# Float-layer score operands: selected by 0/1 products on TensorE and laid in SBUF, instead of a trip through DRAM

## The chip, the cores and the metric

The kernel runs on one core of a Trainium2 chip. The metric is the device time of one execution in microseconds; lower is better. The profile is that of one execution.

## The reference, cut to what matters

The input x is 2 batches of 512 rows of 128 numbers; a context of 2 x 77 rows goes with it. Four blocks follow one another, each with attention over the whole batch row: block 0 has quantised self-attention (a1), quantised cross-attention (a2) and a gated MLP (ff0). Block 1 (L1) is float cross-attention, block 2 is causal self-attention (SA), cross-attention (CA) and an MLP (ff2), block 3 (L3) is causal cross-attention with 8 heads of 16; the others have 16 heads of 8. The four float attentions compute what matters here:

```
q, k, v = x @ Wq (+bq), kv @ Wk (+bk), kv @ Wv (+bv), split into H heads of 128/H
scores  = q . k (per head), masked above the diagonal where causal, scaled
out     = softmax(scores) @ v, heads joined
```

All is float32.

## The kernel before

**Exact scores from bfloat16.** The float layers split each float32 query and key into three bfloat16 parts: `high` (ScalarE, out of PSUM), then `low`, `middle` and `lower` (VectorE). A score is then the sum of six products of parts, so one head's operand has six blocks of 8 (or 16) rows. The six are stacked over the partitions, and one bfloat16 product of 96 rows gives the score: QS for queries (the buffer BIG), KS for keys, both [partition, batch, head, position].

**The way of the parts (before).** Part p of a query or key lies in PARTS as [128 dims, positions], with a head's dims spread over partitions. `Sync.part` writes each part to a DRAM buffer, `Sync.stack` reads it back in three runs of blocks (RUNS), now with the block's dims on the partitions and the heads side by side. For each of the four layers and two batches that is three writes and three reads for the queries and as many for the keys. All DMAs are issued by SyncE in one order of its own; `stack` waits until the previous layer's `tile` steps of the same batch no longer read the buffer.

**Attention of a float layer.** Heads go in groups of four. For each group: `rows` (TensorE, query rows by keys) and `row_max` (VectorE) give the negated maxima; `shift`, `shift_turn`, `shift_take` turn them into two rows of bfloat16 parts, and `shift_stack`, a DMA, puts them under the queries (rows 96 and 97, against ones in KS). `tile` (TensorE) computes the shifted scores with keys on the partitions, `tile_exp` (ScalarE) the exponentials, `sum` (TensorE) the product with the values, `group` and `return` and `divided` bring the rows back. Self-attention has four key tiles, cross-attention one of 77 keys.

**The order.** A planner (class `Plan`) in the file lists every step with its engine, an assumed cost and landing time, what it comes after and which PSUM banks it takes. It simulates a list schedule, whose priorities are the path to the end plus a table of hand-searched numbers (BONUS). The result is the order of each engine's instructions and the place in PSUM. Each engine runs its list strictly in order. Where the plan sees TensorE without work for 0.7 us or more, it puts in dummy products (`fill`, L959), which keep the engine busy. There are two pairs of banks (P0, P1), two half banks (H0, H1, together also a pair), and MB and PV.

**Names and lines.** `part` L877, `stack` L899, `shift_stack` L906, `high` L1619 and L1621, `low` L1420, `middle` L1432, `lower` L1439, `rows` L1147 (mask L1151), `row_max` L1475, L1479, L1482, `tile` L1179 (mask L1182), `tile_exp` L1659, `sum` L1198, MLP products L1090, L1092, `root` L1694 (GpSimd), the quantised layer's maxima L1343.

Of the kernel before, what the change touches and what calls it, by code (L numbers as in the profile page):

```python
# [28 lines left out]
P = 128  # L29
# [15 lines left out]
PARTS_ORDER = {"q": (0, 1, 2), "k": (2, 1, 0)}  # L45
RUNS = ((5, 0, 2, 1), (3, 0, 1, 2), (0, 0, 0, 3))
BLOCKS = 6
GROUP = 4
SHIFT_ROW = 96
# [86 lines left out]
for L_ in FLOAT_LAYERS:  # L136
    L_.row_steps = ([(0, 0)] if L_.self_attention else []) + [(c, p) for c in range(L_.self_attention, L_.chunks)
                                                             for p in range(2)]
    L_.tile_steps = [(k, p) for k in range(L_.key_tiles) for p in range(2) if (k, p) != (3, 1)]
# [7 lines left out]
PROJECTS = [(w, "a1", b) for b in range(B) for w in "kqv"] + [(w, "a2", b) for w in "kvq" for b in range(B)]  # L147
UNIT_STEPS = ("scores", "max", "exp", "recip", "factor", "round", "rest", "ptrans", "pttake", "pv")
# [12 lines left out]
    ('', 'sa_o', 0): -7, ('', 'sa_o', 1): 9, ('', 'sa_x', 0): 222, ('', 'sa_x', 1): 96, (0, 'ca', 0): -178,  # L161
# [1642 lines left out]
```

## Time and profile before

| | before |
|---|---|
| time, median of 3 runs | 521.39 us (518.12 to 523.13) |
| profiled execution | 521.01 us, span 519.2 us |
| mean granted TensorE clock | 0.938 of full speed |
| busy: TensorE | 429.3 us (83%) |
| busy: VectorE | 363.7 us (70%) |
| busy: ScalarE | 300.8 us (58%) |
| busy: GpSimd | 171.6 us (33%) |
| DMA | 27.96 MB, 15189 packets |

The quantised block ends around 205 us. L1 runs to about 275 us, SA to 395, CA to 450, ff2 and L3 to the end. TensorE's time includes the dummy products. A share of busy time is a mean over stages; what sets the end of each stage is read from the waits there. Durations of the rows are from the profiled execution.

### The profile page before, as it was taken

Reading aid. Unit: us, or ns where it says so; the run is one execution under the profiler, and the core shown is the slowest. Engines: PE = TensorE matmul, PEld = TensorE weight load, DVE = VectorE, ACT = ScalarE, POOL = GpSimd, SP = SyncE. Lnnn points to the kernel's source line nnn. Section 1 sums busy time; section 2 is a strip of 40 time slices with the busy share of each in tenths; the row PEclk is TensorE's granted clock in tenths of the full one; section 3 lists DMA queues with packets and bytes.
Section 4 is the critical chain, followed back from the end, with each engine's and each line's share of the span. In section 5 each row is a group of like instructions: output and inputs, shape, how many; then the busy total and the mean of one; then the engine's idle time right before and its main releaser. Section 6 shows DMA issues by size and latency. Waiting matters only on the chain.

```text
span 519.2 us, 11568 instructions
## 1 busy us (share of the span) xinstructions
PE 429.3 (83%) x4098; PEld 280.8 (54%) x4098; DVE 363.7 (70%) x868; ACT 300.8 (58%) x810; POOL 171.6 (33%) x335
## 2 busy tenths in 40 slices
PE   5978788878788779998896499999996779998793
PEld 4645455555456565663544255665665535567561
DVE  4899999999988686463565298983145625696374
ACT  2897989888999995228290016258851237500422
POOL 1378888888887886200000000000000000120000
PEclk9999999999999999999799599999999658999867
DMA  7798000000000000214007226000005120004301
GB/s 235 258 360 195 7 16 9 9 1 2 2 3 1 3 3 1 61 32 95 3 11 129 44 62 124 3 3 2 5 13 106 43 53 8 17 10 91 93 3 40
DMA packets 15189, 27.96 MB, mean 54 GB/s; under 512 B 5594, under 2 KB 12778, under 8 KB 13994
## 3 DMA queue, kind: packets, MB, share of 16 engines
q1 hardware_dynamic: 15132, 27.22, 20.6%
q8 instruction: 33, 0.54, 0.5%
q14 instruction: 24, 0.20, 0.1%
HBM read 21.89 MB, written 4.81 MB: 51 GB/s over the span
## 4 chain that ended last, share of the span: by engine, by line
PE 30%; DVE 10%; DMA 8%; issue 8%; POOL 6%; ACT 3%; SPq 1%; POOLq 0%; DVEq 0%; ACTq 0%
PE PVb L1198 6%; POOL SCRATCH L1735 5%; PE PAIR L1147 4%; PE PAIR L1179 4%; DVE NM L1479 4%; DMA k_parts_sa<-PARTS 2%; DMA BIG<-MT 2%; PE MBb L1105 1%; PE PAIR L1092 1%; PE PAIR L1210 1%; DMA BIG<-q_parts_ca 1%; ACT SCRATCH L1659 1%; PE PAIR L959 1%; PE MBb L1210 1%; DMA BIG<-q_parts_sa 1%
## 5 line engine op out<-in xcount | busy, mean ns | idle before, releaser
L1735 POOL TENSOR_SCALAR SCRATCH<-EB,RW 128x512 f16<-128x512 f32 (+1 forms) x224 | 122.9, 549 | 18.8 <-PE PAIR L1043 0.9
L1589 ACT ACTIVATE EB<-PAIR,NM 128x512 f32<-128x512 f32 (+1 forms) x256 | 126.2, 508 | 4.0 <-ACT NM L1577 0.7
L1694 POOL TENSOR_TENSOR RS<-VE,HALF 128x4 f32<-128x4 f32 x16 | 16.6, 1036 | 298.3 <-DVE VE L1263 179.5
L1343 DVE TENSOR_REDUCE MX<-PAIR 128x2 f32<-128x1024 f32 x64 | 77.5, 1212 | 1.5 <-PE PAIR L1022 1.2
L1147 PE MATMUL PAIR<-KS,BIG 96*128 96x77 bf16 (+4 forms) x422 | 48.5, 255 | 29.9 <-DMA KS<-k_parts_sa 11.6
L959 PE MATMUL PAIR<-MASK,IDB 128*128 128x256 bf16 x453 | 60.9, 281 | 4.9 <-DMA MASK<-in_masks_c 4.9
L1043 PE MATMUL PAIR<-IDH,SCRATCH 128*128 128x128 f16 (+1 forms) x640 | 49.3, 220 | 11.1 <-POOL SCRATCH L1735 5.9
L1378 DVE TENSOR_SCALAR SCRATCH<-PAIR 128x1024 bf16<-128x1024 f16 (+1 forms) x80 | 54.3, 680 | 4.5 <-PE PAIR L1043 4.3
L1479 DVE TENSOR_REDUCE NM<-PAIR 128x2 f32<-128x1024 f32 (+2 forms) x43 | 40.3, 981 | 22.1 <-PE PAIR L1151 22.0
L1147 PEld LDWEIGHTS PAIR<-KS,BIG 96*128 96x128 bf16 x422 | 29.3, 114 | 48.4 <-issue 24.8
L1482 DVE TENSOR_REDUCE NM<-PAIR 128x8 f32<-128x616 f32 x40 | 30.4, 794 | 35.6 <-PE PAIR L1147 35.4
L1179 PE MATMUL PAIR<-BIG,KS 98*77 98x512 bf16 (+4 forms) x186 | 49.4, 353 | 5.8 <-DMA BIG<-MT 2.8
L1589 ACT ACTIVATION_READ_ACCUMULATOR EB<-PAIR,NM 128x1 f32 x256 | 52.5, 205 | 0.0
L959 PEld LDWEIGHTS PAIR<-MASK,IDB 128*128 128x128 bf16 x453 | 44.0, 101 | 13.6 <-DMA MASK<-in_masks_c 4.9
L1043 PEld LDWEIGHTS PAIR<-IDH,SCRATCH 128*128 128x128 f16 (+1 forms) x640 | 37.0, 101 | 21.3 <-POOL SCRATCH L1735 19.4
L1659 ACT ACTIVATE EB<-PAIR 77x1024 f32<-77x1024 f32 (+3 forms) x45 | 38.0, 900 | 16.4 <-PE PAIR L1179 9.7
L1022 PE MATMUL PAIR<-BIG,SCRATCH 128*128 128x512 bf16 x128 | 43.2, 382 | 4.2 <-ACT EB L1589 2.3
L1659 ACT ACTIVATE SCRATCH<-PAIR 77x1024 f32<-77x1024 f32 (+3 forms) x44 | 37.6, 907 | 9.4 <-PE PAIR L1182 8.9
L1552 ACT COPY HT<-MBb 128x512 f32<-128x512 f32 x15 | 8.8, 590 | 52.8 <-PE MBb L976 52.8
L1665 ACT COPY OP<-PVb 128x512 f32<-128x512 f32 x28 | 16.3, 584 | 35.6 <-PE PVb L1198 35.6
L1062 PE MATMUL PVb<-SCRATCH 128*128 128x8 bf16 x512 | 22.5, 168 | 13.6 <-DVE SCRATCH L1378 13.6
L1062 PEld LDWEIGHTS PVb<-SCRATCH 128*128 128x128 bf16 x512 | 17.8, 97 | 28.8 <-DVE SCRATCH L1378 28.4
(153 smaller groups left out, 754.7 us busy)
## 6 DMA issues: line engine op xcount, KB each, us to landing
BIG<-in_zeros_c SPq DMA_DIRECT2D x1, 2048.0 KB, 8.4
V<-in_v_c SPq DMA_DIRECT2D x1, 2048.0 KB
BIG<-in_zeros_c SPq DMA_DIRECT2D x1, 1792.0 KB, 8.5
KS<-in_zeros_c SPq DMA_DIRECT2D x1, 1536.0 KB
q_parts_l<-PARTS SPq DMA_DIRECT2D x12, 128.0 KB, 1.7
BIG<-q_parts_l SPq DMA_DIRECT2D x4, 384.0 KB
Rrows<-in_rows SPq DMA_DIRECT2D x1, 1024.0 KB, 11.7
BIG<-q_parts_l SPq DMA_DIRECT2D x4, 256.0 KB
```

The costliest lines, as they stand in the source:

```text
L959: pe.matmul(bank[:, 0:2 * P], IDB[:, :], MASK[:, :, :], start=True, stop=True)
L1022: ins = pe.matmul(pair_of(("scores", g))[:, i, :], q, KBD[:, b, heads[i], :], start=True, stop=True)
L1043: last = pe.transpose(th[0:L.key_rows, m * P:(m + 1) * P], PQ[:, g % NR, i, j * width:(j + 1) * width], IDH[:, :])
L1062: last = pe.matmul(o, ptv[:, c:c + P], VI[:, b, j, h * DH0:(h + 1) * DH0], start=(j == 0), stop=(j == QT - 1))
L1147: last = pe.matmul(out, QS[0:SHIFT_ROW, b, h, t * P:(t + 1) * P], keys_of(L, b)[0:SHIFT_ROW, h, 0:n], start=True, stop=not masked)
L1179: last = pe.matmul(out, keys_of(L, b)[0:r, h, k * P:k * P + kn], QS[0:r, b, h, lo:SEQ], start=True, stop=not L.causal)
L1343: ins = dve.tensor_reduce(MX[:, g % NR, 0:2], banks[:, :, :], AX_X, ALU.max)
L1378: dve.tensor_scalar(PT[0:kn, g % 2, :], half_of(("ptrans", g))[0:kn].bitcast(F16), ROUND_HALF + 255.0, ROUND_HALF, ALU.min, ALU.subtract). ...
L1479: ins = dve.tensor_reduce(NM[:, b, i % 2, heads, c], src[:, :, 0:(c + 1) * P], AX_X, ALU.max, negate=True)
L1589: ins = act.activation(E[:, r, bank, at:at + L.keys], banks[:, bank, at:at + L.keys], ACT.Exp, bias=NM0[:, r, i:i + 1], scale=Scalar.scale ...
L1659: act.activation(dst, src, ACT.Exp, scale=L.scale).then_inc(*tile_exp_ready.tick((name, b, i, k, p)))
L1735: ins = pool.tensor_scalar(PQ[:, r, bank, at:at + L.keys], E[:, r, bank, at:at + L.keys], RW[:, r, i:i + 1], ROUND_HALF, ALU.mult, ALU.add)
```

## The change

The parts stay on the chip. A new TensorE step `select` multiplies PARTS by a constant matrix of zeros and ones (`selectors`, SEL), which picks each head's dims and puts them on the rows of its blocks. It works on 32 dims at a time: four heads of 8 or two of 16. A half `hf` of the dims has two such quarters (m), each with a bank of its own, and a slot `s`. For queries of the 16-head layers a result has two heads: the even one on rows 0 to 47, the odd one on rows 64 to 111. The products of the three parts are added up in PSUM. Then `lay`, on ScalarE or VectorE as LAY_ENGINE says, copies the result to QS or KS. Queries and self-attention keys have four such steps, keys of 77 two.

Since two heads share a column of QS, the keys of one must be zero on the other's rows: a new GpSimd step `clear` zeroes all of KS at the start, and the keys are laid in two copies, even heads and odd heads. The products have 112 rows instead of 96. The shift rows are now four (112 to 115), with ones and zeros in KS; L3 needs two DMAs for its shift. The load of zeros into KS goes, and the selectors are loaded when the first batch's quantised scores are done, into the part of BIG that batch 0's queries no longer need. The weights need not be reordered any more. BONUS is a new table, so the whole plan has another order.

```diff
-PARTS_ORDER = {"q": (0, 1, 2), "k": (2, 1, 0)}
-RUNS = ((5, 0, 2, 1), (3, 0, 1, 2), (0, 0, 0, 3))
+BLOCK_PARTS = {"q": (0, 1, 2, 0, 1, 0), "k": (2, 1, 0, 1, 0, 0)}
-SHIFT_ROW = 96
+SHIFT_ROW = 112
...
+LAY_ENGINE = {("q", True, 0, 0): "ACT", ("q", True, 0, 1): "DVE", ("q", True, 1, 0): "ACT", ("q", True, 1, 1): "ACT",
+              ("k", True, 0, 0): "ACT", ("k", True, 0, 1): "DVE", ("k", True, 1, 0): "ACT", ("k", True, 1, 1): "DVE",
+              ("k", False, 0, 0): "ACT", ("k", False, 1, 0): "DVE"}
...
+        for b in range(B):
+            self.step("POOL", ("clear", b), b, 2.6, [])
+        self.steps["load", 4]["after"] += [("clear", b) for b in range(B)]
+        self.step("SP", ("load", 5), 0, 0.6, [("scores", BASE["a1", 0] + len(A1.units) - 1)], landing=6.0)
...
-        for part, source in enumerate(("high", "middle", "lower")):
-            self.step("SP", ("part",) + key + (part,), b, 0.58, [(source,) + key], landing=1.80)
-        for part in range(3):
-            self.step("SP", ("stack",) + key + (part,), b, 0.38,
-                      [("part",) + key + (part,)] + after, landing=2.3 if n < P else 3.0)
-        self.parts_left[w] = [("part",) + key + (part,) for part in range(3)]
+        for hf, s in L.lays[w]:
+            self.step("PE", ("select",) + key + (hf, s), b, 0.85 if n == SEQ else 0.60,
+                      [("lower",) + key, ("load", 5)], take="pair")
+            engine = LAY_ENGINE[w, n == SEQ, hf, s]
+            halves = 2 if w == "k" and L is not L3 else 1
+            cols = 2 * SEQ if n == SEQ else 4 * CTX
+            self.step(engine, ("lay",) + key + (hf, s), b,
+                      halves * (0.14 + 0.00074 * cols if engine == "ACT" else 0.12 + 0.00104 * cols),
+                      [("select",) + key + (hf, s)] + after, give=("select",) + key + (hf, s))
...
+        def laid_from(w, name, b, hf, s):
+
+            L, pair = LAYERS[name], pair_of(("select", w, name, b, hf, s))
+            if w == "q":
+                dst = QS[0:SHIFT_ROW, b, 4 * hf:4 * hf + 4, :].rearrange("p (m s) c -> p m s c", s=2)[:, :, s, :]
+                return [(dst, pair[0:SHIFT_ROW])]
...
+            for odd, rows in ((0, slice(0, 64)), (1, slice(64, SHIFT_ROW))):
+                heads = KS[rows, b, 8 * hf:8 * hf + 8, 0:L.keys].rearrange("p (m s x) c -> p m s x c", m=2, s=2)[
+                    :, :, :, odd, :]
+                if L.self_attention:
+                    found.append((heads[:, :, s, :], pair[rows]))
...
-            def part(w, name, b, part):
...
-            def stack(w, name, b, run):
...
+            def select(w, name, b, hf, s):
...
+                for slot in [s] if n == SEQ else range(2):
+                    at = 0 if n == SEQ else slot * n
+                    for part in range(3):
...
+                        for m in range(2):
+                            rows = slice(32 * (2 * hf + m), 32 * (2 * hf + m + 1))
+                            last = pe.matmul(banks[0:SHIFT_ROW, m, at:at + n], selector(L, w, slot, part)[rows],
+                                             PARTS[rows, i, part, 0:n], start=(part == 0), stop=(part == 2))
+                last.then_inc(*selected.tick((w, name, b, hf, s)))
...
-                        last = pe.matmul(out, QS[0:SHIFT_ROW, b, h, t * P:(t + 1) * P],
-                                         keys_of(L, b)[0:SHIFT_ROW, h, 0:n], start=True, stop=not masked)
+                        last = pe.matmul(out, QS[0:SHIFT_ROW, b, column_of(L, h), t * P:(t + 1) * P],
+                                         KS[0:SHIFT_ROW, b, h, 0:n], start=True, stop=not masked)
...
+            def lay(*step):
+
+                keys_free(nc.vector, *step)
+                for dst, src in laid_from(*step):
+                    ins = nc.vector.tensor_copy(dst, src)
+                ins.then_inc(*laid_by_vector.tick(step))
...
+            def clear(b):
+
+                nc.gpsimd.memset(KS[:, b, :, :].rearrange("p h c -> p (h c)").bitcast(F32), 0.0).then_inc(
+                    *cleared.tick(b))
```

`keys_free` waits for the `select` step and then, as `stack` did, for the previous layer's tiles of the batch. `rows` waits for the lays of its own half of the heads only.

## Rows read from the trace of the kernel before

**Rows 1.** Busy time by stretch: PE, PEld, DVE, ACT, POOL, then clock, DMA, GB/s.

```profile
0.00:205.00 205.00, 165.05 (x1835) 108.73 (x1835) 180.94 (x390) 172.36 (x621) 155.96 (x321) 1.00 0.23 70
295.00:340.00 45.00, 41.70 (x390) 27.01 (x389) 40.86 (x59) 15.82 (x24) 0.00 (x0) 0.97 0.26 55
340.00:380.00 40.00, 38.96 (x428) 24.66 (x426) 16.09 (x37) 29.01 (x47) 0.00 (x0) 1.00 0.04 7
```

**Rows 2.** The same view for line 959 (fillers) on TensorE alone: busy, clock, DMA.

```profile
295.00:380.00 85.00, 4.30 (x29) 0.98 0.15 32
205.00:519.20 314.20, 43.22 (x331) 0.90 0.20 43
```

**Rows 3.** Chain of waits around SA's first row products: start us, us, what.

```profile
275.54 0.69 DVE PARTS L1439
277.17 10.93 DMA k_parts_sa<-PARTS
288.16 4.84 DMA KS<-k_parts_sa
293.05 0.61 PE PAIR L1147
```

**Rows 4.** Timeline of VectorE, the last split step (start us, us, instruction): CA, L3, L3.

```profile
392.37 0.69 DVE L1439 TENSOR_TENSOR PARTS<-REM,PARTS 128x512 bf16<-128x512 f32 x1
...
470.60 0.69 DVE L1439 TENSOR_TENSOR PARTS<-REM,PARTS 128x512 bf16<-128x512 f32 x1
...
485.38 0.69 DVE L1439 TENSOR_TENSOR PARTS<-REM,PARTS 128x512 bf16<-128x512 f32 x1
```

**Rows 5.** Timeline of TensorE, first row products of L1, CA, CA, L3, L3.

```profile
247.95 0.44 PE L1147 MATMUL PAIR<-KS,BIG 96*128 96x77 bf16 x8 [2.25 <-issue]
...
404.18 1.72 PE L1147 MATMUL PAIR<-KS,BIG 96*128 96x77 bf16 x24 [5.45 <-DMA BIG<-q_parts_ca]
...
422.08 1.20 PE L1147 MATMUL PAIR<-KS,BIG 96*128 96x77 bf16 x16 [2.97 <-issue]
...
478.57 0.20 PE L1147 MATMUL PAIR<-KS,BIG 96*128 96x77 bf16 x1 [2.25 <-issue]
...
493.67 0.22 PE L1147 MATMUL PAIR<-KS,BIG 96*128 96x77 bf16 x1 [2.46 <-issue]
```

**Rows 6.** Chain of waits, a shift copy in CA.

```profile
413.84 2.17 DMA BIG<-MT
```

**Rows 7.** Busy time by stretch, as rows 1, where the clock was low.

```profile
250.00:255.00 5.00, 5.00 (x31) 2.01 (x24) 2.68 (x8) 1.06 (x2) 0.00 (x0) 0.53 0.00 0
400.00:410.00 10.00, 5.82 (x48) 4.30 (x49) 4.14 (x8) 0.58 (x1) 0.00 (x0) 0.52 0.18 42
420.00:430.00 10.00, 7.92 (x55) 4.52 (x56) 4.20 (x10) 3.45 (x5) 0.00 (x0) 0.50 0.01 2
495.00:500.00 5.00, 4.87 (x39) 2.81 (x38) 3.94 (x10) 0.75 (x2) 0.00 (x0) 0.50 0.00 0
```

**Rows 8.** Timeline of TensorE: full and narrow float32 products of 512 columns.

```profile
219.79 1.02 PE L1092 MATMUL PAIR<-HT,W 128*128 128x512 f32 x2
...
425.48 1.94 PE L1198 MATMUL PVb<-EB,V 77*32 77x512 f32 x8
...
434.45 1.06 PE L1198 MATMUL PVb<-EB,V 77*32 77x512 f32 x8
```

**Rows 9.** Timeline of TensorE: two neighbouring bfloat16 products of 512 columns.

```profile
316.15 0.38 PE L1147 MATMUL PAIR<-KS,BIG 96*128 96x512 bf16 x1
316.43 0.38 PE L1147 MATMUL PAIR<-KS,BIG 96*128 96x512 bf16 x1
```

**Rows 10.** Groups by line and shape: count, busy us, mean ns, idle before.

```profile
L1343 DVE TENSOR_REDUCE MX<-PAIR 128x2 f32<-128x1024 f32 x64 | 77.5, 1212 | 1.5 <-PE PAIR L1022 1.2
L1659 ACT ACTIVATE EB<-PAIR 77x1024 f32<-77x1024 f32 x20 | 19.4, 1016 | 11.4 <-PE PAIR L1179 9.7 <-PE PAIR L1182 1.6
```

**Rows 11.** Timeline of GpSimd at the start.

```profile
5.33 1.02 POOL L1694 TENSOR_TENSOR RS<-VE,HALF 128x4 f32<-128x4 f32 x1 [4.44 <-DVE VE L1265]
```

More of the change, by code:

```diff
@@ L138 @@
                                                              for p in range(2)]
+    L_.lays = {w: [(hf, s) for hf in range(2) for s in range(2 if w == "q" or L_.self_attention else 1)] for w in "qk"}
+    L_.half = (lambda i: i // 2) if L_.H == H0 else (lambda i: i)
     L_.tile_steps = [(k, p) for k in range(L_.key_tiles) for p in range(2) if (k, p) != (3, 1)]
@@ L399, in split @@
         self.step("DVE", ("lower",) + key, b, 0.12 + 0.62 * n / SEQ, [("middle",) + key])
-        after = [("load", 4)]
-        if L is not L1:
-            after += self.tiles(BEFORE[L.name], b)
-        elif w == "q":
+        after = [("load", 5)] if L is L1 else self.tiles(BEFORE[L.name], b)
+        if L is L1 and w == "q":
             after.append(("scores", BASE["a1", b] + len(A1.units) - 1))
-        for part, source in enumerate(("high", "middle", "lower")):
-            self.step("SP", ("part",) + key + (part,), b, 0.58, [(source,) + key], landing=1.80)
-        for part in range(3):
-            self.step("SP", ("stack",) + key + (part,), b, 0.38,
-                      [("part",) + key + (part,)] + after, landing=2.3 if n < P else 3.0)
-        self.parts_left[w] = [("part",) + key + (part,) for part in range(3)]
+        for hf, s in L.lays[w]:
[7 more added lines that the diff above has]
+                      [("select",) + key + (hf, s)] + after, give=("select",) + key + (hf, s))
+        self.parts_left[w] = [("select",) + key + step for step in L.lays[w]]
     def tiles(self, L, b):
@@ L436, in group @@
                       (0.107 * c + 0.225) * heads / 2 if sa else 0.38 if L.causal else 0.30,
-                      [("stack", w, L.name, b, run) for w in "qk" for run in range(3)] + [older and ("shift",) + older],
+                      [("lay", w, L.name, b) + step for w in "qk" for step in L.lays[w] if step[0] == L.half(i)]
+                      + [older and ("shift",) + older],
                       take="bank" if sa and c < 2 else "pair")
@@ L690, in build @@
         MB = psum("MBb", [P, SEQ])
-        parts_dram = {(w, L.name, b): nc.dram_tensor(f"{w}_parts_{L.name}_{b}", [3, L.dh, L.H, SEQ if w == "q" else L.keys],
-                                                   BF16).ap()
-                      for w in "qk" for L in FLOAT_LAYERS for b in range(B)}
         loaded_x = [signal(f"loaded_x{b}") for b in range(B)]
@@ L789, in pair_of, with column_of, last_of @@
             return BANKS[("P0", "P1", "H0").index(PLAN.place[key][0])]
-        def keys_of(L, b):
-            flat = KS[:, b, :, :].rearrange("p h c -> p (h c)")
-            return flat[:, 0:L.H * L.keys].rearrange("p (h c) -> p h c", h=L.H)
+        def column_of(L, h):
+            return h // 2 if L.H == H0 else h
+        def last_of(signal, events):
+            return max([signal.at(e) for e in events], key=lambda r: r[1])
         def half_of(key):
@@ L927, in build @@
             read = {p: [] for p in ("MB", "PV", "P0", "P1", "H0", "H1")}
-            loaded = {}
+            by_bank = {}
             seen = {}
@@ L1129, in kv @@
                 last.then_inc(*projected.tick(("v", name, b)))
+            def select(w, name, b, hf, s):
+                pe, L, key = nc.tensor, LAYERS[name], ("select", w, name, b, hf, s)
+                n = SEQ if w == "q" else L.keys
+                banks, i = pair_of(key), "qk".index(w)
+                Tensor.first("selectors", loaded_selectors.at("all"))
+                Tensor.claim(PLAN.place[key], (laid_by_scalar if LAY_ENGINE[w, n == SEQ, hf, s] == "ACT" else
+                                               laid_by_vector).at((w, name, b, hf, s)))
+                for slot in [s] if n == SEQ else range(2):
+                    at = 0 if n == SEQ else slot * n
+                    for part in range(3):
+                        if part:
+                            Tensor.first((w, name, b, part), parts_ready.at((w, name, b, part)))
+                        else:
+                            Tensor.first((w, name, b, part), high_ready.at((w, name, b)))
+                        for m in range(2):
+                            rows = slice(32 * (2 * hf + m), 32 * (2 * hf + m + 1))
+                            last = pe.matmul(banks[0:SHIFT_ROW, m, at:at + n], selector(L, w, slot, part)[rows],
+                                             PARTS[rows, i, part, 0:n], start=(part == 0), stop=(part == 2))
+                last.then_inc(*selected.tick((w, name, b, hf, s)))
+                selected.tick((w, name, b), 0)
             def rows(name, b, i, c, p):
@@ L1135, in rows @@
                 Tensor.first("masks", loaded_masks.at("all"))
-                Tensor.first((name, b, "rows"), stacked["k", b].at(name), stacked["q", b].at(name))
+                half = L.half(i)
+                for w in "kq":
+                    for engine, laid in (("ACT", laid_by_scalar), ("DVE", laid_by_vector)):
+                        events = [(w, name, b, *step) for step in L.lays[w]
+                                  if step[0] == half and LAY_ENGINE[(w, w == "q" or L.self_attention) + step] == engine]
+                        if events:
+                            Tensor.first((name, b, "rows", w, half, engine), last_of(laid, events))
                 Tensor.claim(PLAN.place[key], row_maxima_ready.at((name, b, i, c, p)))
@@ L1178, in tile @@
                         out = pair_of(key)[0:kn, m, lo:SEQ]
-                    last = pe.matmul(out, keys_of(L, b)[0:r, h, k * P:k * P + kn], QS[0:r, b, h, lo:SEQ],
-                                     start=True, stop=not L.causal)
+                    last = pe.matmul(out, KS[0:r, b, h, k * P:k * P + kn],
+                                     QS[0:r, b, column_of(L, h), lo:SEQ], start=True, stop=not L.causal)
                     if L.causal:
@@ L1623, in high, with lay @@
                 Scalar.parts_left[w] = name, b
+            def lay(*step):
+                keys_free(nc.scalar, *step)
+                for dst, src in laid_from(*step):
+                    ins = nc.scalar.copy(dst, src)
+                ins.then_inc(*laid_by_scalar.tick(step))
             def shift_take(name, b, i):
@@ L1782 @@
     head_mask = (r[:, None] // DH0 == np.arange(H0)[None]).astype(np.float32)
+    ones = np.zeros((2 * SHIFT_PARTS, B, H0, SEQ), bf)
+    selectors = np.zeros((D, 2, 2, 2, 3, SHIFT_ROW), bf)
+    for m in range(2):
+        ones[SHIFT_PARTS * m:SHIFT_PARTS * (m + 1), :, m::2] = 1.0
+    for dim in range(D):
+        for i, w in enumerate("qk"):
+            for block, part in enumerate(BLOCK_PARTS[w]):
+                h, d = dim % 32 // DH0, dim % DH0
+                selectors[dim, 0, i, h // 2, part, 64 * (h % 2) + DH0 * block + d] = 1.0
+                selectors[dim, 1, i, dim % 32 // L3.dh, part, L3.dh * block + dim % L3.dh] = 1.0
+    ones, selectors = ones.reshape(2 * SHIFT_PARTS, -1), selectors.reshape(D, -1)
     v = np.zeros((B * QT * H0, PAD), np.float32)
```

143 lines of the change are left out of this document (73 added, 70 removed), and 171 rows, old and new, of the table BONUS.

## The prediction

> **What bounds the kernel now.** I read five views, in this order. First the busy time by stretch. Up to 205 us, where the quantised layer runs, VectorE is busy 180.94 us of 205 [rows 1]; nothing but a few small steps of the change falls there. The float layers follow, and there TensorE carries the work: 80.66 us of the 85 between 295 and 380 us, with VectorE at 40.86 of 45 in the first part of it [rows 1]. So the second self-attention layer (SA) is nearly full on two engines, and what is added there will be felt. TensorE's time also holds fillers, the plan's own dummy products: 43.22 us after 205 us, but only 4.30 us between 295 and 380 [rows 2]. Many fillers mark a stretch in which TensorE waits.
>
> Second, the chain of waits. For SA, batch 0, the last piece of the keys is begun by VectorE at 275.54; the chain then holds 10.93 us for its write to DRAM, 4.84 us for the read back, and the first row product at 293.05 [rows 3]. This is the longest of the holes, since keys and queries of 512 positions are both being copied at the time.
>
> Third, the timelines of VectorE and TensorE, to find the same hole in the other layers: from the end of the last split (`lower`) to the first row product. CA batch 0: 392.37 + 0.69 to 404.18, 11.1 us. L3 batch 0: 471.29 to 478.57, 7.3 us. L3 batch 1: 486.07 to 493.67, 7.6 us [rows 4, 5]. With SA batch 0 (276.23 to 293.05, 16.8 us) [rows 3] this makes 42.8 us in four holes, all between work that depends on each other. In other batches TensorE idles 2.25 us (L1, batch 1) and 2.97 us (CA, batch 1) ahead of its row products [rows 5], and in CA a shift copy lands only 2.17 us after an issue that had queued behind operand copies on SP [rows 6].
>
> Fourth, the granted clock. After each hole it is at its lower level: 0.53, 0.52, 0.50 and 0.50 in four stretches, 30 us long, in which TensorE is busy 23.6 us [rows 7]. The same four float32 products of a head group take 1.94 us there and 1.06 us at 2.4 GHz [rows 8].
>
> **What is removed.** The 48 writes and 48 reads of operands and their issue on SP, and the wait for them. New way from `lower` to the first row product, for queries: two `select` steps of half 0, then the slower of the two `lay` steps, with three handoffs of about 0.1 us. **Select**: six products of 512 columns, in pairs that use different rows of the array and different banks. No row shows such a pair. From above: one after another they cost 6 x 0.28 us (two neighbouring products of 512 columns start 0.28 us apart [rows 9]), 1.68 us. From below: in pairs, 3 x 0.28 = 0.84 us. I take 0.9, since the nearest row supports overlap: eight narrow float32 products of 512 columns (four heads, two entries each) take 1.06 us, as long as the two entries of one full product, 1.02 us [rows 8]. Those share columns, these rows; hence both ends stay in the range. **Lay**: 1024 columns out of PSUM; ScalarE 1.02 us, VectorE 1.21 us by their instructions of that width [rows 10]. Queries: 0.9 + 0.9 + 1.2 + 0.3 = 3.3 us. SA keys need two copies on VectorE, since even and odd heads go to different rows: 1.8 + 2.4 + 0.3 = 4.5 us.
>
> The four holes shrink from 42.8 to 4.5 + 3 x 3.3 = 14.4 us: **-28.4**. L3's shift copy becomes two DMAs, about +0.6 on the last one's path. Of the waits in the other batches (2.25 + 2.97 + about 2) I take **-5**, part of them being due to other work. Clock: at the upper level 23.6 us of lower-level work would shrink by 43% (1 - the mean of 1.06/1.94 and what unequal pieces leave, say 0.57), 10 us. The remaining 3 to 5 us holes and the tail will still lower it at times: half, **-5**.
>
> The Trainium skill (TensorE: Matmul & The Clock Gate, Part 3, The mechanism) says that products on different rows of the array overlap, starting some 4 ns apart; by it a select is at its lower end. No row here shows row tiles. Against the change speaks TensorEngine Tiling (Array Packing), Key Properties: a change of tiling mode drains TensorE. In this trace the narrow products meet full ones without a gap (the chain of waits gives them 0.99 us before the next product), so I add nothing.
>
> **What is added.** 40 large selects (four for each of eight query operands and two SA key operands), 36 us, and 12 small ones at about 0.5, 6 us: 42 us of TensorE. VectorE gets 8 x 1.2 + 4 x 2.4 and about 4 for small keys, 23 us; ScalarE 24 x 1.0 + 4 x 2.0 and small ones, 36 us. The first pair of each half-hole is already counted above. Of the rest:
> - SA, 295 to 380 us: 12 selects, 10.8 us, against 4.3 idle and 4.3 of fillers [rows 1, 2]; VectorE gets 8.5 us (batch 0's second half 2.4, batch 1's 6.1) where it has 4.1 free. **+6**.
> - L1: 8 selects, 7.2 us, among float32 products of the first MLP, with some fillers to take their place: **+3**. CA and L3: second halves and the other batch, **+3** and **+2**; ScalarE and VectorE have room there.
> - Before 205 us: small key steps on a full VectorE, **+1**. Two GpSimd memsets of 4096 float32 a partition stand ahead of the first `root`, which starts at 5.33 and takes 1.02 [rows 11]. No row shows a large memset; they hide if both end before about 6.3. From none of it late to 5 us late, I take **+1**; their cover is the load of x.
> - `lay` waits in order on ScalarE and VectorE where the copy waited on SP; its condition, the previous layer's tiles, is met long before in CA and L3, and at most costs tile exponentials behind it in SA.
>
> Sum: -28.4 - 5 - 5 + 0.6 + 6 + 3 + 3 + 2 + 1 + 1 = -21.8. The profiled execution took 521.0 us (span 519.2 and 1.8 around it), 0.4 below the median of the runs. 521.0 - 21.8 = 499.2; I predict **499 us**.
>
> **Rivals.**
> - *Full relief*: the clock comes back everywhere (-5 more), and fillers give way to the selects, so that additions cost half (-8): 486 us. For it: 43.2 us of fillers. Against: few of them lie in SA.
> - *Given back in SA and L1*: the holes close, but the layers are bound by the sum of TensorE's work and VectorE's maxima; additions reach the path at 30 instead of 16 us: 513 us. For it: rows 1's 80.66 of 85. Against: holes are holes on all engines, and their end moves everything behind them.
> - *Selects run one after another*: each large one costs 0.8 us more. Eight of them lie in the holes (+6), and of the other 32 about 80% are felt (+21): 499 + 27 = 526 us, and slower by over 1% with all of them felt, 531. It breaks even at (22 / 40 + 0.9), some 1.45 us a select. For it: no row shows row pairs. Against: the column pairs [rows 8].
> - *Another order*: the whole plan is ordered anew, and a new wait (a bank pair held by a select, a lay ahead of a maximum) takes the place of the DMA's: 515 to 525, around no change. That the change doesn't do what it says isn't possible: the DRAM buffers are gone.
>
> **Chances.** My forecast 0.46, full relief 0.17, given back 0.19, another order 0.09, one after another 0.09. The predicted time is that of the first. The range takes in the first three: 485 to 514. Faster by over 1% (below 516.2; 1% is about what a measurement can tell here): 0.82. Within 1%: 0.09 (the upper tail of given back, and parts of the last two). Slower: 0.09 (the rest of the last two).
>
> **What the profile after would show.** No DMA of parts; DMA busy share near 0 in the float layers apart from shift copies. From SA's last split to its first row product 4 to 6 us, not 16.8; in L3 3 to 4, not 7.5. Six products of a select in 0.8 to 0.9 us; at 1.6 the serial rival holds. Mean granted clock above 0.96, from 0.938. TensorE's fillers down to 25 us or fewer, and its busy share over 85%. The first stage as long as before, within 3 us. I would be wrong if SA, from its first row product to its last sum, grew by more than 12 us, or if the first `root` started after 9 us.

## The result, and the profile after

| | before | after |
|---|---|---|
| time, median of 4 runs on one chip | 522.26 us (518.12 to 523.41) | 496.04 us (495.22 to 499.55) |
| ratio, 95% interval | | 0.9524 (0.9453 to 0.9596) |
| profiled execution | 521.0 us | 496.4 us, span 494.6 us |
| mean granted TensorE clock | 0.938 | 0.986 |

The changed kernel is 26 us (4.8%) faster; 499 us was predicted, 485 to 514 as the range. From the page of the changed kernel, in the order busy time by engine, clock and DMA share in 40 slices, DMA totals:

```profile
PE 420.7 (85%) x4220; PEld 264.5 (53%) x4242; DVE 388.4 (79%) x894; ACT 335.6 (68%) x852; POOL 182.0 (37%) x337
...
PEclk9999998999999999999999999999999999999987
DMA  6809401000000000000000000000000000000001
...
DMA packets 6834, 14.29 MB, mean 29 GB/s; under 512 B 1956, under 2 KB 5108, under 8 KB 6260
```

After the eighth slice no DMA is seen but small ones until the output is stored in the last slice. The clock is at its upper level but for short stretches, the last two slices among them. VectorE, ScalarE and GpSimd carry more work than before. Busy time by stretch, the columns of [rows 1]; the first three answer to its stretches:

```profile
0.00:205.00 205.00, 158.43 (x1784) 106.75 (x1807) 181.74 (x391) 172.97 (x624) 162.45 (x317) 0.99 0.20 64
...
295.00:340.00 45.00, 43.24 (x426) 26.29 (x423) 35.08 (x65) 30.45 (x44) 1.01 (x1) 1.00 0.01 2
340.00:380.00 40.00, 37.93 (x403) 23.31 (x402) 30.11 (x66) 23.39 (x37) 1.04 (x1) 1.00 0.01 2
380.00:494.60 114.60, 98.03 (x910) 58.95 (x908) 81.35 (x249) 61.33 (x87) 11.70 (x9) 0.96 0.02 7
```

The first stage is much as it was. The fillers (L981 now, same columns as [rows 2]) fell from 43.2 us to 6.76 + 1.81 + 7.22 = 15.8 us:

```profile
205.00:295.00 90.00, 6.76 (x53) 4.97 (x54) 1.00 0.01 2
295.00:380.00 85.00, 1.81 (x14) 0.99 (x11) 1.00 0.01 2
380.00:494.60 114.60, 7.22 (x54) 5.00 (x54) 0.96 0.02 7
```

**The hole of SA, batch 0**, which was 16.8 us [rows 3]. The timeline of all engines, weight loads left out, from the last split step (L1489) to the first row product (L1197):

```profile
276.14 0.68 DVE L1489 TENSOR_TENSOR PARTS<-REM,PARTS 128x512 bf16<-128x512 f32 x1
276.52 0.87 PE L1170 MATMUL PAIR<-PARTS,BIG 32*112 32x512 bf16 x12
...
277.48 1.22 DVE L1500 CAST BIG<-PAIR 112x1024 bf16<-112x1024 f32 x1 [0.66 <-DVE PARTS L1489]
277.50 1.01 ACT L1686 CAST BIG<-PAIR 112x1024 bf16<-112x1024 f32 x1 [0.25 <-PE PAIR L1170]
277.92 1.78 PE L1170 MATMUL PAIR<-PARTS,BIG 32*112 32x512 bf16 x12
...
278.81 2.02 ACT L1686 CAST KS<-PAIR 64x1024 bf16<-64x1024 f32 x2 [0.31 <-PE PAIR L1170]
...
279.74 3.71 DVE L1500 CAST KS<-PAIR 64x1024 bf16<-64x1024 f32 x3 [0.55 <-PE PAIR L1170]
280.21 1.53 PE L1170 MATMUL PAIR<-PARTS,BIG 32*112 32x512 bf16 x12
...
282.67 0.38 PE L1197 MATMUL PAIR<-KS,BIG 112*128 112x512 bf16 x1
```

Selects and lays follow one another, and 276.82 to 282.67 is 5.9 us. In between TensorE has other work too. The other three holes, each the end of L1489 to the first L1197 in the same view: CA, batch 0, 379.89 to 387.49, 7.6 us, with 2.4 us of SA's tile products ahead of the first select and a 2.4 us sum of SA behind it; L3, 453.05 to 457.55, 4.5 us, and 466.18 to 468.97, 2.8 us. Together 20.7 us instead of 42.8. And these 20.7 us are hardly holes any more. The sum lines of the busy time in the four stretches, whole TensorE and then its fillers before, and whole TensorE after (no filler stands there):

```profile
sum 42.82, PE 20.22 PEld 15.46 DVE 14.26 ACT 5.55 POOL 3.12; mean PE 5.06 PEld 3.86 DVE 3.57 ACT 1.39 POOL 0.78
sum 42.82, PE 14.71 PEld 11.95; mean PE 3.68 PEld 2.99
```

```profile
sum 20.74, PE 18.81 PEld 10.07 DVE 10.93 ACT 15.61 POOL 1.26; mean PE 4.70 PEld 2.52 DVE 2.73 ACT 3.90 POOL 0.32
```

Of 42.8 us TensorE did useful work in 5.5; of 20.7 it did in 18.8, selects included. So 37.3 us without work became 1.9. The idle time ahead of the row products shows the same without the choice of four places. Groups by shape, the last part being idle time and what ended it; first the kernel before, then the changed one:

```profile
L1147 PE MATMUL PAIR<-KS,BIG 96*128 96x77 bf16 x320 | 21.8, 229 | 16.3 <-issue 9.9 <-DMA BIG<-q_parts_ca 5.5 <-DVE NM L1482 0.3
L1147 PE MATMUL PAIR<-KS,BIG 96*128 96x512 bf16 x32 | 11.1, 411 | 12.5 <-DMA KS<-k_parts_sa 11.6 <-DMA BIG<-q_parts_sa 0.9
```

```profile
L1197 PE MATMUL PAIR<-KS,BIG 112*128 112x77 bf16 x320 | 17.5, 203 | 3.2 <-DVE BIG L1500 1.0 <-DVE NM L1539 0.9 <-ACT EB L1723 0.4
L1197 PE MATMUL PAIR<-KS,BIG 112*128 112x512 bf16 x32 | 10.4, 381 | 0.8 <-ACT BIG L1686 0.3 <-DVE NM L1536 0.2
...
L1170 PE MATMUL PAIR<-PARTS,BIG 32*112 32x512 bf16 x240 | 29.9, 387 | 2.1 <-DVE BIG L1500 1.2 <-DVE NM L1536 0.4
L1686 ACT CAST BIG<-PAIR 112x1024 bf16<-112x1024 f32 x24 | 23.8, 1015 | 27.6 <-PE PAIR L1170 27.5
L1500 DVE CAST BIG<-PAIR 112x1024 bf16<-112x1024 f32 x8 | 9.8, 1224 | 9.0 <-PE PAIR L1170 8.3 <-DVE PARTS L1489 0.7
```

28.8 us of waiting became 4.0, with another 2.1 ahead of the large selects. A large select costs 29.9 / 40 = 0.75 us of TensorE; the lays have the durations of [rows 10].

**A balance of TensorE after 207 us**, where the float layers begin. The first line of each fence is all of TensorE (busy 263.12 us and so on), the second its fillers alone; before, then after:

```profile
207.00:519.20 312.20, 263.12 (x2252) 171.11 (x2250) 181.01 (x476) 128.49 (x189) 15.66 (x14) 0.90 0.20 44
207.00:519.20 312.20, 43.22 (x331) 32.13 (x331) 0.90 0.20 44
```

```profile
207.00:494.60 287.60, 260.29 (x2411) 156.38 (x2411) 205.61 (x503) 161.91 (x227) 17.96 (x16) 0.98 0.01 4
207.00:494.60 287.60, 15.79 (x119) 10.97 (x119) 0.98 0.01 4
```

Busy less fillers is useful work: 219.9 us before, 244.5 after. The rest, idle or filler, is time without work: 92.3 before, 43.1 after. So the change took 49.2 us without work away and added 24.6 us of useful work; 24.6 is what the span lost. The experiments use this balance. Its weak point is the border at 207 us: another order can move products across it (1921 useful ones are recorded behind it before, 1974 in the run e9 below). Over the whole execution useful work went from 346.0 to 368.0 us and time without work from 173.2 to 126.6.

### The profile page after: what moved, and what is told of

It reads as the page before. It is cut to its first block, busy times and chain, and to the rows that moved or that the text cites. A ratio compares the mean times of both kernels' runs of the same rounds, so it can differ in the third digit from the quotient of the medians.

```text
span 494.6 us, 11867 instructions
## 1 busy us (share of the span) xinstructions
PE 420.7 (85%) x4220; PEld 264.5 (53%) x4242; DVE 388.4 (79%) x894; ACT 335.6 (68%) x852; POOL 182.0 (37%) x337
## 4 chain that ended last, share of the span: by engine, by line
PE 33%; DVE 13%; issue 5%; ACT 5%; POOL 4%; POOLq 0%; DVEq 0%; ACTq 0%
PE PVb L1248 7%; PE PAIR L1229 5%; DVE NM L1536 4%; PE PAIR L1170 4%; PE PAIR L1197 3%; POOL SCRATCH L1804 2%; DVE NM L1539 2%; PE MBb L1260 2%; PE MBb L1127 1%; ACT SCRATCH L1723 1%; POOL RS L1763 1%; PE PAIR L1114 1%; ACT EB L1723 1%; ACT BIG L1686 1%; DVE X L1447 1%
## 5 line engine op out<-in xcount | busy, mean ns | idle before, releaser
L1763 POOL TENSOR_TENSOR RS<-VE,HALF 128x4 f32<-128x4 f32 x16 | 18.7, 1169 | 261.9 <-DVE VE L1313 137.2
L1229 PE MATMUL PAIR<-BIG,KS 116*77 116x512 bf16 (+4 forms) x180 | 49.0, 353 | 2.5 <-ACT EB L1723 0.7
L1197 PE MATMUL PAIR<-KS,BIG 112*128 112x77 bf16 (+4 forms) x420 | 42.8, 231 | 6.4 <-DVE NM L1536 1.5
L1044 PE MATMUL PAIR<-BIG,SCRATCH 128*128 128x512 bf16 x106 | 38.7, 392 | 9.7 <-ACT EB L1646 7.3
L1686 ACT CAST BIG<-PAIR 112x1024 bf16<-112x1024 f32 x24 | 23.8, 1015 | 27.6 <-PE PAIR L1170 27.5
L981 PE MATMUL PAIR<-MASK,IDB 128*128 128x256 bf16 x245 | 34.5, 286 | 4.9 <-DMA MASK<-in_masks_c 4.9
L1170 PE MATMUL PAIR<-PARTS,BIG 32*112 32x512 bf16 (+1 forms) x384 | 34.5, 324 | 2.5 <-DVE BIG L1500 1.2
L1197 PEld LDWEIGHTS PAIR<-KS,BIG 112*128 112x128 bf16 x420 | 24.2, 100 | 22.1 <-DVE NM L1536 5.3
L1729 ACT COPY OP<-PVb 128x512 f32<-128x512 f32 x28 | 16.3, 583 | 26.6 <-PE PVb L1248 26.5
L1634 ACT ACTIVATE NM<-MX,QSc 128x2 f32<-128x2 f32 (+1 forms) x80 | 24.2, 302 | 12.8 <-DVE MX L1393 11.8
```

The lines of the kernel that those rows point to most:

```text
L1044: ins = pe.matmul(pair_of(("scores", g))[:, i, :], q, KBD[:, b, heads[i], :], start=True, stop=True)
L1170: last = pe.matmul(banks[0:SHIFT_ROW, m, at:at + n], selector(L, w, slot, part)[rows], PARTS[rows, i, part, 0:n], start=(part == 0), stop= ...
L1197: last = pe.matmul(out, QS[0:SHIFT_ROW, b, column_of(L, h), t * P:(t + 1) * P], KS[0:SHIFT_ROW, b, h, 0:n], start=True, stop=not masked)
L1229: last = pe.matmul(out, KS[0:r, b, h, k * P:k * P + kn], QS[0:r, b, column_of(L, h), lo:SEQ], start=True, stop=not L.causal)
```

## The experiments

What each kernel did, with this balance where it matters (same two views, worked out the same way). The kernel before was measured again beside each set: 519.9 us for e1 to e4, 522.8 for e5 to e8, 520.5 for e9 to e12. The ratios are to these, so times of different sets compare within some 3 us only.

| run | time us | ratio to before (95%) | useful | without work | clock after 207 |
|---|---|---|---|---|---|
| before | 520 to 523 | 1 | 219.9 | 92.3 | 0.90 |
| after | 496.0 | 0.952 (0.945 to 0.960) | 244.5 | 43.1 | 0.98 |
| copies of 8 columns (e2) | 485.7 | 0.931 (0.923 to 0.938) | 213.0 | 65.1 | 0.99 |
| selects, lays of 8 columns (e6) | 487.4 | 0.933 (0.926 to 0.940) | 232.7 | 46.5 | 0.95 |
| loop turned round (e1) | 497.5 | 0.954 (0.946 to 0.961) | 247.0 | 42.3 | 0.98 |
| same rows (e5) | 529.9 | 1.017 (1.006 to 1.027) | 282.9 | 37.8 | 0.93 |
| before, found orders (e9, e10) | 510.5, 511.4 | 0.981, 0.984 (0.976 to 0.991) | 210.7, 209.8 | 91.6, 90.9 | 0.98 |
| clearing later (e7) | 502.1 | 0.963 (0.956 to 0.969) | 249.5 | 43.1 | 0.98 |
| changed, found order (e11) | 502.6 | 0.967 (0.962 to 0.971) | 241.5 | 50.0 | 0.99 |
| changed, no table (e3) | 541.2 | 1.038 (1.030 to 1.047) | 253.1 | 79.4 | 0.96 |
| before, no table (e4) | 536.0 | 1.028 (1.019 to 1.036) | 222.8 | 107.5 | 0.93 |
| changed, old table (e8) | 531.1 | 1.018 (1.010 to 1.025) | 244.4 | 77.3 | 0.99 |
| before, new table (e12) | 546.4 | 1.051 (1.046 to 1.056) | 217.0 | 119.6 | 0.93 |

### What the copies cost before

```diff
-sp.dma_start(dram[...part].rearrange("d h c -> (d h) c"), PARTS[:, i, part, 0:n])
+sp.dma_start(dram[...part].rearrange("d h c -> (d h) c")[:, 0:8], PARTS[:, i, part, 0:8])
...
-sp.dma_start(dst.rearrange("p h c -> p (h c)"), src)
+sp.dma_start(dst[:, 0, 0:8], src[:, 0:8])
```

Two memsets on GpSimd also zero the keys once, behind the second `root`.

> The kernel before, its order unchanged, but each write of a part to DRAM and each read back moves only 8 columns of 8 to 128 rows; the scores are then wrong, as the operands are left out (keys are zeroed once at the start instead). The two DMAs and their waits remain. My account, that amount and queueing of the copies make the holes: SA's hole from 16.8 to about 6 us, CA's from 11.1 to 5, L3's from 7.5 to 5, clock back in places, time about 500 us. Rival, that the fixed latency of two DMAs makes them: holes nearly as before, time above 513 us.

485.7 us: in the old order the bytes of the copies cost 34 us. The four holes came out as expected (5.1, 5.5, 4.9 and 5.4 us, together 20.8), but the time is 14 us lower than expected. The prediction had removed 38, which includes the two DMAs that stay here. Their price is not shown. The idle time ahead of the row products is 1.6 us, and of the 65 us without work 41.7 are fillers, which this order contains whether or not they are needed; idle time proper is 23.4 us, against 27.3 in the changed kernel.

### What the selects and lays cost after

```diff
-last = pe.matmul(banks[0:SHIFT_ROW, m, at:at + n], ..., PARTS[rows, i, part, 0:n], ...)
+last = pe.matmul(banks[0:SHIFT_ROW, m, at:at + 8], ..., PARTS[rows, i, part, 0:8], ...)
...
-ins = nc.vector.tensor_copy(dst, src)      (and the copy on ScalarE)
+ins = nc.vector.tensor_copy(few(dst), few(src))      (8 columns of each head)
```

> The changed kernel in its own order, with every select product and every copy out of PSUM cut to 8 columns (the scores are wrong, the operands are left out). It prices the work that the change adds. My forecast had 16 us for it on the path: 480 us here. Rival, that the added work is felt nearly in full (42 us of TensorE): 460 us; other rival, that it is hidden: above 490 us.

487.4 us: the columns are worth 8.7 us on the path (10 by the ratios), where the prediction had added 16 for all the added work. After 207 us 12 us of useful TensorE time, 18 of VectorE and 28 of ScalarE went. This is a lower bound for the added work. The products of 8 columns still take 16.3 us of TensorE, where the full ones take 35.5, and the clock fell to 0.95, so that what is left ran more slowly. 520 - 34 + 9 = 495 us comes near the result, but each half leaves out part of its price and is measured in another order, so the agreement proves little.

### One after another, or side by side

```diff
-for part in range(3):
-    ... wait for this part
-    for m in range(2):
+for m in range(2):
+    for part in range(3):
+        ... wait for this part
```

> The changed kernel with one loop turned round: a select step now does the three products of one 32-row quarter and then the three of the other, so neighbouring products share their rows of the array and cannot overlap. Same products, same order of steps. If the pairs ran at once (my account), a large select goes from 0.78 us to about 1.6 us; 40 x 0.8 is 32 us, of which 60 to 80% should be felt: 515 to 522 us. If TensorE has slack where the selects stand (rival), the select doubles and the time stays below 504 us. If pairs never overlapped (second rival), nothing changes: 496 us.

497.5 us (0.954, 0.946 to 0.961), like the changed kernel. By its time alone this is what was expected if pairs never overlapped. The trace says otherwise: the six products took 0.86 us as before, though three on the same rows stood next to each other in the program. In most groups of six the records start at 0, 10, 260, 270, 476 and 486 ns. The two that start 10 ns apart can't be on the same rows, where starts lie 216 ns apart (next run). So this was no test of the rival, because the products weren't serialised. The next run therefore made the rows themselves the same.

```diff
-rows = slice(32 * (2 * hf + m), 32 * (2 * hf + m + 1))
+rows = slice(64 * hf, 64 * hf + 32)
```

> The changed kernel, but both quarters of a select step multiply the same 32 rows, so no two of its six products can overlap (the scores are wrong: every second quarter of the operand is left out and the first stands in its place). The earlier run, which only turned the loop round, left the select at 0.79 us, so it did not price what it was meant to. Here a large select should take 6 x 0.216 = 1.3 us, +0.5 each. If the 40 large selects stand where TensorE is the bound, 60 to 80% of 20 us is felt: 508 to 513 us. Rival, that they stand in slack: below 502 us.

529.9 us. Groups of TensorE by shape, this kernel:

```profile
L1170 PE MATMUL PAIR<-PARTS,BIG 32*112 32x512 bf16 x240 | 56.7, 399 | 1.0 <-DVE BIG L1500 0.4 <-DVE NM L1536 0.3 <-ACT BIG L1686 0.2
L1170 PE MATMUL PAIR<-PARTS,BIG 32*112 32x77 bf16 x144 | 9.7, 224 | 0.3 <-DVE SCRATCH L1428 0.3
```

A large select is 56.7 / 40 = 1.42 us instead of 0.75. That and the small ones (9.7 instead of 5.6) are 31 us of TensorE, and the time rose by 34, where 508 to 513 us was expected. By the balance useful work grew by 38 us and time without work shrank by 5: some 5 us were hidden, and some 7 came from elsewhere, as the clock fell to 0.93. Why it fell with TensorE busier is not shown. The pairing of rows is what makes the change pay in this order: without it the kernel is 1.7% slower than before (0.6 to 2.7%).

### The clearing on GpSimd

The two memsets (L1755) stand ahead of the first `root` (L1763). Timelines of GpSimd and VectorE at the start of the changed kernel:

```profile
0.95 6.96 POOL L1755 MEMSET KS<- 128x4096 f32 x2
8.02 1.02 POOL L1763 TENSOR_TENSOR RS<-VE,HALF 128x4 f32<-128x4 f32 x1
```

```profile
5.01 2.93 DVE L1315 TENSOR_SCALAR VE<-MV 128x4 f32<-128x4 f32 x1
...
11.42 0.17 DVE L1315 TENSOR_SCALAR VE<-MV 128x4 f32<-128x4 f32 x1
```

The `root` starts 2.7 us later than before [rows 11]. Moved behind the second `root`:

```diff
+_rest = [k for k in PLAN.order["POOL"] if k[0] != "clear"]
+_at = _rest.index(("root", "ln1", 1)) + 1
+PLAN.order["POOL"] = _rest[:_at] + [("clear", 0), ("clear", 1)] + _rest[_at:]
```

> The changed kernel with the two GpSimd memsets of 3.51 us each moved behind the second root of the first normalisation, where GpSimd idles 8 us; all else in the same order. The first root should start at 5.3 instead of 8.02 us, and the quantised part end 2 to 2.7 us earlier: 493.7 us. Rival, that the root was covered by other waits: no change.

502.1 us (0.963, 0.956 to 0.969), 6 us slower than the changed kernel where 1 to 2 faster was expected. The timeline:

```profile
11.05 6.96 POOL L1759 MEMSET KS<- 128x4096 f32 x2
11.13 7.53 DVE L1328 TENSOR_SCALAR N<-X,MV,RS 128x128 f32<-128x128 f32 x4 [1.13 <-POOL RS L1767]
```

The first `root` starts at 5.36 us as expected. But four VectorE instructions that take 1.12 us elsewhere took 7.53, and end 0.65 us after the memsets. The one at 5.01 above does the same, 2.93 us for 0.17, and ends 0.03 us after them. Both are `tensor_scalar`. Not all of VectorE stood still: in the changed kernel its first statistics, from 3.68 us on beside the memsets, took their usual 0.87 us. So the clearing belongs where VectorE has no such work waiting. Of the two places tried, 0.95 us, before x lands, is the better.

### How much is the order

The plan's order was found anew for the changed kernel, so two kernels with no bonuses at all were compared, each `BONUS.clear()` ahead of `PLAN = Plan()`:

> The changed kernel with its table of hand-searched priorities emptied, so that the order follows from path lengths alone. To be read against the next run, which does the same to the kernel before. If the change of mechanism brings the gain, the ratio of the two stays about 0.95 (0.92 to 0.98); both are slower than their searched versions, by some 3 to 8%: here about 520 us.

> The kernel before with its table of priorities emptied. Mechanism account: about 545 us, 5% above the changed kernel in its plain order. Rival, that the new table of priorities brought the gain and not the way of the operands: the two plain orders come out within 1% of each other, or this one ahead.

541.2 and 536.0 us: with plain orders the changed kernel is the slower one, by 5 us (1%). The expected 0.95 failed, and the rival that was named for it, the table, has what it forecast. The mechanism is there, 28 us less without work (79.4 against 107.5), but the 30 us of selects and what goes with them cost as much. Next the tables (`BONUS = {...}`) were swapped:

> The changed kernel with the table of priorities of the kernel before. In plain order (both tables empty) the changed kernel measured 541 us and the one before 536 us, so the way of the operands alone gained nothing there. If the order found for the changed kernel is what brings its gain, this run falls back to 520 to 545 us. If the way of the operands brings it whatever the order, it stays below 508 us.

> The kernel before with the changed kernel's table of bonuses: the fourth corner beside before, after, and the changed kernel with the old table (531). Theory A (the change is worth its 5% in any good order): the time stays about where before is, 515 to 525. Theory B (a table fits one set of steps only): 526 to 540; its own plan says 515 with the old landing times and 530 with measured ones.

531.1 and 546.4 us; 520 to 545 was expected for the first, 526 to 540 for the second if a table fits one set of steps only. Against no table, its own table is worth 45 us to the changed kernel and the old one 10; to the kernel before its own is worth 16 us, and the new one costs 10. With the new table both kernels differ by 9% (496.0 to 546.4), with the old one the changed kernel is 1.7% slower. What the mechanism is worth can't be read at an order made for something else, and the shipped gain of 26 us is that of the mechanism and its own table together.

The last question was whether the old kernel had been held back by its plan. It assumes a landing of 1.8 us for a write and 2.3 to 3.0 for a read, whatever else is under way; SA's took 10.9 and 4.8 [rows 3]. Its own arithmetic ends at 482, 37 us ahead of the measured span; that of the changed kernel ends at 496.4 and the measured span is 494.6. This holds for every table: the kernel before ran 28 to 37 us longer than planned (before, e4, e12), the changed kernel 0 to 7 us shorter (after, e3, e8, e11). In the kernel before, the plan was told what copies take, and the table was searched again:

```diff
-self.step("SP", ("part",) + ..., b, 0.58, [(source,) + key], landing=1.80)
+self.step("SP", ("part",) + ..., b, 0.42, [(source,) + key], landing=0.1)
+self.step("DMA", ("moved",) + ..., b, 0.9 * n / SEQ, [("part",) + ...], landing=1.3)
...
-self.step("SP", ("stack",) + ..., b, 0.38, [("part",) + ...] + after, landing=2.3 if n < P else 3.0)
+self.step("SP", ("send",) + ..., b, 0.38, [("moved",) + ... for each part it carries] + after, landing=0.1)
+self.step("DMA", ("stack",) + ..., b, 1.3 * parts * n / SEQ, [("send",) + ...], landing=1.6)
```

> The kernel before with nothing of its data path changed. Its plan is told what a copy takes: each write and each read of operands gets a time on a DMA resource of its own (0.9 us and 1.3 us times the pieces a read carries, at 512 positions, landing 1.3 and 1.6 us later), where it had a fixed landing of 1.8 and 2.3 to 3 us; a new table of bonuses was then searched for this plan, which ends at 502.6 by its own arithmetic (the shipped table: 531 by the same arithmetic, 520 measured). Theory A (the transport itself costs most of the gain; no order can hide it): 512 to 522 us. Theory B (most of the holes came from a plan that did not know how long the copies take, so that it put too little between a split and its row products): 500 to 508 us, the holes filled with other work and the idle time of TensorE ahead of its row products down from 29 us to under 12.

> As the run before, with the table of a second search from another seed (planned end 504.5). It shows how much of the time is the luck of one table: Theory B expects it within 6 us of the first; if the two differ by more than 10 us, neither says much of the transport.

> The changed kernel, its plan given measured durations (GpSimd's clear 3.5 us instead of 2.6, a select 0.79 and 0.45 instead of 0.85 and 0.60) and a table searched for it as long as the two tables of the kernel before (planned end 498.7; the shipped table, planned 496.4 with the old durations, measured 496). If both kernels' times follow such plans within some 3 us, this one takes 495 to 502 us, and the mechanism at equally searched orders is worth the difference to the two runs of the kernel before (about 5 us by the plans). If the shipped table is better than a search of this length finds, the comparison of searched orders understates the change by as much as this run is above 496.

510.5 and 511.4 us for the kernel before, 502.6 for the changed one (its plan with measured durations of `clear` and `select`). The two of the kernel before lie within 1 us of each other. The first lies between the two theories' numbers, and the profile says why. Whole TensorE and its fillers (L1339) in the first of them:

```profile
207.00:509.30 302.30, 269.48 (x2433) 176.44 (x2431) 184.74 (x481) 129.16 (x190) 17.30 (x20) 0.98 0.22 45
207.00:509.30 302.30, 58.81 (x459) 44.05 (x459) 0.98 0.22 45
```

```profile
L1527 PE MATMUL PAIR<-KS,BIG 96*128 96x77 bf16 x320 | 16.4, 199 | 2.3 <-DVE NM L1862 1.9 <-ACT MT L2011 0.3
L1527 PE MATMUL PAIR<-KS,BIG 96*128 96x512 bf16 x32 | 10.3, 381 | 0.7 <-DVE NM L1859 0.6
```

The idle time ahead of the row products is gone, 28.8 us down to 3.0, as theory B said; but not because work had come into it. Useful work took 210.7 us instead of 219.9 and the time without work stayed (91.6 against 92.3). The plan now knew where it would wait and laid fillers there, 58.8 us instead of 43.2; the clock after 207 us went from 0.90 to 0.98, and useful work took 9.2 us less, of 9.9 us of span. Over the whole execution it took 346.0 us before and 331.3 and 333.8 in the two runs, while time without work stayed or grew (173.2, then 178.0 and 173.9). The products are the same, so I put their shorter time down to the clock; no run has this order without its fillers. Neither search found other work for the holes, which is theory A's part: SA's is still 17.3 us long.

So of the 26 us about 10 are what the old way gets too once its plan knows its copies, and the remaining 15 are 48 us less without work against 34 us of useful work more, most of it selects. At equally long searches of mine the difference is 8 us (502.6 to 510.5, intervals of the ratios apart), since the shipped table of the changed kernel, which measures 496, is better than what I found. Between 8 and 15 us is thus the gain that the way of the operands keeps here; a longer search for either kernel could move it. No run that computes the whole beat it.

## Why the prediction was right, by its own steps

- **The holes** (-28.4): right in kind, somewhat small in effect. The four are 20.7 us long, not 14.4, though only 1.9 us of that is without work. SA was put at 4.5 and is 5.9, L3 batch 0 at 3.3 and is 4.5, CA batch 0 at 3.3 and is 7.6: the prediction let `select` start with `lower`'s end, but TensorE is busy with other products, in CA with SA's tile products and a sum. In L3 batch 1 it is 2.8 us.
- **All that is removed** (-28.4 - 5 - 5 = -38): 34 us by the run with small copies, 10% less. That run keeps two short DMAs a part, so the full removal was not measured.
- **Clock** (-5): mis-sized, and by more than half. [rows 7] takes 30 us of the lower level, with 23.6 us busy. The trace of the kernel before has seven such stretches after 207 us (from 250.29, 284.43, 400.48, 417.55, 478.99, 492.64 and 513.12 us on). Their sum lines, whole TensorE and its fillers:

```profile
sum 64.10, PE 41.44 PEld 27.67 DVE 27.94 ACT 11.99 POOL 1.04; mean PE 5.92 PEld 3.95 DVE 3.99 ACT 1.71 POOL 0.15
sum 64.10, PE 3.35 PEld 2.12; mean PE 0.48 PEld 0.30
```

  These 64.1 us, at a granted clock of 0.50 (1.2 GHz) throughout, hold 38.1 us of useful work. The changed kernel has two, 470.69 to 474.11 us and the tail from 487.76, with 3.4 us of it. By the prediction's own 43% this is 15 us less TensorE time, an estimate; how much of it lay on the path no run shows. The argument for taking half, that holes of 3 to 5 us would still lower the clock, failed.
- **Select** (0.9 us, bounds 0.84 and 1.68): 0.75 us in the mean and 0.85 for six in a row. Overlap was the right choice; both bounds were too high, because I misread [rows 9] as neighbours. Between those two products of 512 columns stands a mask product, as the full timeline of TensorE before shows:

```profile
316.15 0.38 PE L1147 MATMUL PAIR<-KS,BIG 96*128 96x512 bf16 x1
316.37 0.22 PE L1151 MATMUL PAIR<-MASK,IDB 128*128 128x128 bf16 x1
316.43 0.38 PE L1147 MATMUL PAIR<-KS,BIG 96*128 96x512 bf16 x1
```

  A product of 512 columns thus takes 0.22 us of TensorE, not 0.28; three are 0.65, six 1.3, and the runs gave 0.75 and 1.42. The serial rival's price (526 to 531) was right all the same: 529.9.
- **Added work** (+16 of 42 us): 35.5 us of TensorE (29.9 + 5.6), less than the 42. Their columns, with those of the lays, cost the path 8.7 us; what the rest of each instruction costs is not shown, so the term may be too high by up to 7 us, and by how much stays open. Fillers made way, 27 us of them in all, which fits. Both arguments of *full relief*, the clock and the fillers, point the right way; it still missed (486), with holes that gave 22 us and not 28.4 as the one shortfall I can name. The holes missed by +6.4, the clock by -5 or more, and the added work by up to -7, yet the profiled execution was only 3 us below the sum. That the misses cancel so well is luck.
- **SA** (+6): from its first row product to its last sum it takes 282.67 to 387.56 us, 104.9, against 293.05 to 387.96, 94.9. That is +10, and within the 12 that would have spoken against the forecast; the last normalisation of L1's second batch now falls into it (its `root` at 303.8 instead of 280.5), so that it isn't all SA's own growth. The key lays are on the chain of waits of the changed kernel there (start us, us, what):

```profile
279.77 1.20 issue
280.97 1.23 DVE KS L1500
282.23 1.22 DVE KS L1500
283.46 1.23 DVE KS L1500
284.72 5.21 DVE NM L1536 x5
```

  The maxima of the next head groups wait behind three key lays on VectorE, the engine that the +6 was put down to.
- **Start** (+1): the quantised layer's first maximum starts at 17.32 us instead of 16.31. But the step's reason was incomplete: not only does `root` queue behind the memsets, a VectorE `tensor_scalar` stands still beside them too. The first `root` starts at 8.0, inside the 9 allowed.
- **Another order**: given 0.09 as a rival, it was the assumption under all the rest. With another order the same change gives 531 or 541 us. That the table fitted couldn't be seen in the profile of before; the sum could only be right because a table at least as good as the old one came with the change. That, too, was luck as far as the prediction goes.
- **Forecasts of the profile**: fillers 15.8 us (at most 25), clock 0.986 (over 0.96), TensorE 85% busy (over 85), SA's hole 5.9 us (4 to 6), L3's holes 4.5 and 2.8 (3 to 4), all in or next to what was said.

## What to carry to other kernels

Here the trip of operands through DRAM cost its holes twice, once as idle time and once as clock in the work that followed. A plan that knew the true landing times got the second part back with fillers; the first was saved only by moving fewer bytes or by another path for the data. The small selecting products paid only in pairs on different rows. And in a kernel whose order is searched, compare data paths after a search for each, since a table fitted to one was worth 45 us there and cost 10 in the other.

## What the runs showed of the hardware that was not expected

- **TensorE looks past its neighbours.** With three products on the same 32 rows ahead of three on others, the six still took 0.86 us, against 1.50 when all six use the same rows. The starts differ from group to group (0, 260, 513, 516 ns in one, 0, 10, 260, 270 in most), so the pairing isn't fixed in the program; that the engine makes it is inferred, as the records don't name rows. In the changed kernel the two products of a pair mostly start 3 to 4 ns apart, and the next pair 216 or 260 ns after the first. The Trainium skill (TensorE: Matmul & The Clock Gate, Part 3, The mechanism) gives some 4 ns; this trace agrees.
- **A GpSimd memset stops some VectorE work.** 4096 float32 a partition take 3.5 us, and `tensor_scalar` instructions begun beside two of them took 7.53 us instead of 1.12, and 2.93 instead of 0.17. The Trainium skill (SBUF — State Buffer, Who interferes with whom) says that `tensor_scalar` can take the ports that VectorE and GpSimd share, and that whoever issues first then holds them for its whole instruction; the trace agrees, since both were `tensor_scalar` from SBUF to SBUF, and the statistics beside the same memsets kept their 0.87 us.
- **A small GpSimd step sometimes takes three times as long.** In L3 a `root` of 1.0 us took 2.97, beside a lay and normalisation steps of VectorE; in the run with lays of 8 columns the same step took 1.13 us. What holds it is open: with full lays, but each select on the same rows (e5), it took 1.01. The timeline of GpSimd, changed kernel and then that run:

```profile
456.29 2.97 POOL L1763 TENSOR_TENSOR RS<-VE,HALF 128x4 f32<-128x4 f32 x1 [10.72 <-DVE VE L1313]
```

```profile
452.54 1.13 POOL L1766 TENSOR_TENSOR RS<-VE,HALF 128x4 f32<-128x4 f32 x1 [10.72 <-DVE VE L1316]
```
